# Output projection started before the second eviction, and the last result added and stored in two column halves

**Trace summary.** The page is one execution under the profiler, slowest core; times in us unless marked ns, Lnnn a source line. Parts: engine busy times, 40 slices in busy tenths (PEclk is TensorE's granted clock), DMA queues, the critical chain, the costliest instruction groups (busy, mean ns, idle before and its releaser), DMA issues.

```text
span 461.8 us, 9161 instructions
## 1 busy us (share of the span) xinstructions
PE 440.4 (95%) x3024; PEld 333.4 (72%) x3024; DVE 287.9 (62%) x845; ACT 296.8 (64%) x805; POOL 241.9 (52%) x414
## 2 busy tenths in 40 slices
PE   7877899899999999999999999999999999999994
PEld 7475887678776788669776777768767888577662
DVE  5589999264467789561478788933367969411222
ACT  4656563498957733797756953776868653696760
POOL 5473468849443366956048444974136138752230
PEclk9989899899999999999999999999999999999999
DMA  8889848021058159010147448200046050000033
GB/s 283 271 246 314 322 134 284 12 82 46 1 174 285 45 149 308 33 62 0 47 130 232 143 130 260 69 0 1 1 153 214 1 183 1 3 0 1 1 93 91
DMA packets 49619, 55.51 MB, mean 120 GB/s; under 512 B 2275, under 2 KB 35107, under 8 KB 49572
## 3 DMA queue, kind: packets, MB, share of 16 engines
q1 hardware_dynamic: 49572, 54.92, 37.6%
HBM read 46.46 MB, written 8.45 MB: 119 GB/s over the span
## 4 chain that ended last, share of the span: by engine, by line
PE 86%; DVE 5%; POOL 3%; ACT 3%; issue 1%; DMA 1%; DVEq 0%; ACTq 0%; POOLq 0%
PE gen L795 68%; PE attn L795 8%; PE gen L948 6%; PE gen L806 3%; POOL x_off L426 1%; DVE um L602 1%; DVE stat L534 1%; DMA x_in<-in_x 1%; POOL u_rs L448 1%; ACT x_in L665 1%; DVE ustat L568 1%; ACT n L665 0%; DVE xr L615 0%; PE gen L860 0%; ACT vf L662 0%
## 5 line engine op out<-in xcount | busy, mean ns | idle before, releaser
L492 POOL TENSOR_SCALAR prob<-prob,p_inv 128x256 f32<-128x256 f32 x128 | 61.0, 494 | 96.4 <-DVE p_inv L636 96.4
L631 DVE TENSOR_REDUCE neg_max<-attn 128x4 f32<-128x1024 f32 x32 | 39.0, 1219 | 61.4 <-PE attn L795 61.3
L763 ACT ACTIVATE prob<-attn,neg_max 128x256 f32<-128x256 f32 x128 | 58.9, 488 | 10.9 <-DVE neg_max L631 10.7
L795 PE MATMUL gen<-n,wk 128*128 128x256 f32 (+1 forms) x320 | 62.7, 344 | 0.0
L795 PE MATMUL gen<-wv,n 128*128 128x512 f32 x128 | 60.6, 596 | 0.0
L795 PE MATMUL gen<-vx,mb 128*128 128x129 f32 x384 | 54.4, 284 | 3.2 <-DVE mb L561 2.6
L795 PEld LDWEIGHTS gen<-n,wk 128*128 128x128 f32 x320 | 50.1, 194 | 7.7 <-issue 3.9
L795 PEld LDWEIGHTS gen<-vx,mb 128*128 128x128 f32 x384 | 49.9, 199 | 6.8 <-issue 3.8
L662 ACT ACTIVATE prob_t<-gen 128x512 f32<-128x512 f32 x64 | 37.9, 603 | 19.6 <-PE gen L948 19.2
L561 DVE SCALAR_TENSOR_TENSOR mb<-gen,mb 128x384 f32<-128x384 f32 x56 | 30.5, 552 | 26.5 <-PE gen L795 20.4
L662 ACT ACTIVATE um<-gen 128x258 f32<-128x258 f32 x64 | 24.9, 391 | 33.6 <-PE gen L795 32.8
(11 more groups left out here) (114 smaller groups left out, 831.8 us busy)
## 6 DMA issues: line engine op xcount, KB each, us to landing
kx_t<-in_ctx_t SPq DMA_DIRECT2D x16, 512.0 KB, 6.5
vx<-in_ctx SPq DMA_DIRECT2D x32, 256.0 KB, 6.4
mb<-m_rows SPq DMA_DIRECT2D x16, 512.0 KB, 4.7
xr<-in_x SPq DMA_DIRECT2D x8, 1024.0 KB, 5.3
x_in<-in_x SPq DMA_DIRECT2D x14, 512.0 KB, 4.9
out<-xr SPq DMA_DIRECT2D x8, 512.0 KB, 2.8
out<-xr SPq DMA_DIRECT2D x16, 256.0 KB, 3.4
xn<-in_x SPq DMA_DIRECT2D x2, 512.0 KB, 7.1
```

Of the source, the lines that this page charges most:

```text
L492: ins = pool.tensor_scalar(prob[:, b, s, u], prob[:, b, s, u], p_inv[:, b, j, u, i:i + 1], 1.0, ALU.mult, ALU.mult)
L631: dve.tensor_reduce(neg_max[:, b, j].rearrange("p u i -> p (u i)"), attn[n % 2][:].rearrange("p u (i k) -> p u i k", i=2), AX.X, ALU.max, ...
L763: ins = act.activation(prob[:, b, 2 * j + i, u], attn[n % 2][:, u, i * S:(i + 1) * S], ACT.Exp, bias=neg_max[:, b, j, u, i:i + 1], accum_o ...
L795: return pe.matmul(dst, lhs, rhs, start=first, stop=last, skip_group_check=True)
```

**Timings so far.**

| what | value |
|---|---|
| time, median of 3 runs | 463.97 us (461.82 to 464.65) |
| the profiled execution's own time | 463.59 us |
| its span | 461.8 us |
| TensorE matmul busy | 440.4 us (95%) |
| TensorE weight loads busy | 333.4 us (72%) |
| VectorE / ScalarE / GpSimd busy | 287.9 / 296.8 / 241.9 us |
| TensorE's share of the chain that ended last | 86% |

**Computes.**

```python
x = x + xattn(layernorm(x), ctx, ctx, ...)
h = layernorm(x)                       # the ffn is given h, so its residual is h too
# inside the ffn, b=16, t=256, n=64, d=512, 8 heads
for e in range(4):
    xm = layernorm(h[:, e*n:(e+1)*n])[..., :d // 2**e]
    q, k, v = xm @ q_w[:, :m].T + q_b, ...
attn_out = softmax(q k^T * d**-0.5) v
for e in range(4):
    m = d // 2**e
    out = attn_out[:, e*n:(e+1)*n, :m] @ o_w[:m, :m].T + o_b[:m]   # padded with zeros to 512
    outs.append(out + h[:, e*n:(e+1)*n])
x = x + concatenate(outs, axis=1)
```

**Patch.** Three things change. In part o.0, for every pair, the bias and the matmuls that need only `a0` are issued after the first eviction, and the one that needs `a1` waits for the second. In part o.1 of the last pair alone, the 512 columns are computed as two halves of 256, one after the other, the second into a PSUM bank of the attention scores, which is free by then; VectorE adds each half as it comes. The result of this part is stored in two DMAs of 256 columns, each issued after its own addition.

```diff
--- before.py
+++ after.py
@@ -258,6 +258,7 @@
         stored = [sem(f"stored{k}") for k in range(2)]
 
         bank_filled, attn_filled, early_filled = sem("bank_filled"), sem("attn_filled"), sem("early_filled")
+        half_filled, half_added = sem("half_filled"), sem("half_added")
         (x_var, x_scaled, x0_ready, xq_ready, xqt_ready, gpart_ready, gz_ready, abs_ready, ln_ready, m_ready, rows_ready, cols_ready,
          sel_ready, dec_ready, c_ready, u_ready, u_var, u_rstd, x1_ready, rs_ready, xn_ready, x12_ready, n_ready, k_ready, q_ready,
          v_ready, max_ready, exp_done, inv_ready, prob_ready, probt_ready, a_ready, o_added) = (
@@ -373,6 +374,12 @@
                 sp.dma_start(mb[k % NMB][:, :, 0:S], m_rows[p % 2][b * NH:(b + 1) * NH].partition_broadcast(P)).then_inc(mb_loaded[k % 4], 16)
 
             def st(p, k):
+                if k == 1 and p == PAIRS - 1:
+                    sp.wait_ge(half_added, 1)
+                    sp.dma_start(out_d[p, 0, 0:TE, :, 0:S], xr[p % 2][0:TE, 0:G:T, 0:S]).then_inc(stored[p % 2], 16)
+                    sp.wait_ge(o_added, 2 * p + k + 1)
+                    sp.dma_start(out_d[p, 0, 0:TE, :, S:D], xr[p % 2][0:TE, 0:G:T, S:D]).then_inc(stored[p % 2], 16)
+                    return
                 sp.wait_ge(o_added, 2 * p + k + 1)
                 parts = ((1, 0, P), (0, TE, P)) if k == 0 else ((0, 0, TE),)
                 for t, lo, hi in parts:
@@ -395,7 +402,7 @@
             for (what, *args), p in order("sync"):
                 steps[what](p, *args)
             for k in range(2):
-                sp.wait_ge(stored[k], 48 * (PAIRS // 2))
+                sp.wait_ge(stored[k], 48 * (PAIRS // 2) + 16 * (k == (PAIRS - 1) % 2))
 
         @block.gpsimd
         def _(pool):
@@ -636,12 +643,23 @@
                 dve.reciprocal(p_inv[:, b, j].rearrange("p u i -> p (u i)"), p_sum[:, b, j].rearrange("p u i -> p (u i)")).then_inc(inv_ready, 1)
 
             def o(p, k):
-                src = bank.filled(("o", k), p)
                 dve.wait_ge(x12_ready, 2 * p + 2)
                 e = 1 - k
-                for b in range(PB):
-                    dst = xr[p % 2][e * TE:(e + 1) * TE, b * T, 0:D >> e]
-                    ins = dve.tensor_tensor(dst, dst, src[b * TE:(b + 1) * TE, 0:D >> e], ALU.add)
+                parts = (slice(0, D >> e),)
+                if k == 1 and p == PAIRS - 1:
+                    parts = (slice(0, S), slice(S, D))
+                    dve.wait_ge(half_filled, 1)
+                    src = banks[JOB[("o", k), p] % NGEN]
+                else:
+                    src = bank.filled(("o", k), p)
+                for part in parts:
+                    if part.start:
+                        ins.then_inc(half_added, 1)
+                        bank.filled(("o", k), p)
+                        src = attn[0][:, 0]
+                    for b in range(PB):
+                        dst = xr[p % 2][e * TE:(e + 1) * TE, b * T, part]
+                        ins = dve.tensor_tensor(dst, dst, src[b * TE:(b + 1) * TE, part], ALU.add)
                 if k == 0:
                     for half in range(2):
                         w = P >> half
@@ -971,22 +989,32 @@
 
             def o(p, k):
                 dst = bank.free(("o", k), p)
-                pe.wait_ge(a_ready, 2 * p + 2)
                 weight_loaded(p, 3)
                 if p == 0:
                     pe.wait_ge(bias_ready, 1)
                     pe.wait_ge(dve_zeros, 1)
-                e = 1 - k
-                n = D >> e
-                mm(dst[:], ones_r[e][:], ob_r[:], True, False)
-                w = slice(e * P, (e + 1) * P)
-                inputs = [a0[:, w], a1[:, w], a23[:, 0], a23[:, 1]][0:C >> e]
-                for c, tokens in enumerate(inputs):
-                    ins = mm(dst[:, 0:n], tokens, wo[:, c, 0:n], False, c == len(inputs) - 1)
                 if k == 0:
+                    mm(dst[:], ones_r[1][:], ob_r[:], True, False)
+                    pe.wait_ge(a_ready, 2 * p + 1)
+                    mm(dst[:, 0:S], a0[:, P:2 * P], wo[:, 0, 0:S], False, False)
                     for b in range(PB):
-                        late = dst[:, S + b * P:S + (b + 1) * P]
-                        ins = mm(late, a0[:, S + b * P:S + (b + 1) * P], wo[:, 0, 0:P], False, True)
+                        late = slice(S + b * P, S + (b + 1) * P)
+                        mm(dst[:, late], a0[:, late], wo[:, 0, 0:P], False, True)
+                    pe.wait_ge(a_ready, 2 * p + 2)
+                    full(mm(dst[:, 0:S], a1[:, P:2 * P], wo[:, 1, 0:S], False, True))
+                    return
+                inputs = [a0[:, 0:P], a1[:, 0:P], a23[:, 0], a23[:, 1]]
+
+                parts = [(dst, slice(0, D))]
+                if p == PAIRS - 1:
+                    parts = [(dst, slice(0, S)), (attn[0][:, 0], slice(S, D))]
+                    pe.wait_ge(exp_done, 4 * PAIRS)
+                for half, part in parts:
+                    mm(half[:, part], ones_r[0][:], ob_r[:, part], True, False)
+                    for c, tokens in enumerate(inputs):
+                        ins = mm(half[:, part], tokens, wo[:, c, part], False, c == C - 1)
+                    if part.stop < D:
+                        ins.then_inc(half_filled, 1)
                 full(ins)
 
             def warm(p, n, step):
```

**Effect.** Run time went down by 0.6%.

The changed kernel took 460.71 us (median; 459.11 to 462.08) beside 463.91 us for the kernel before (461.82 to 464.65). The ratio is 0.994, with a 95% interval of 0.992 to 0.9959: a gain of 1.9 to 3.7 us. The profiled execution took 459.41 us, with a span of 457.6 us.

What follows compares the result with a forecast made beforehand. The kernel's end was taken as one serial chain; 1.1 us from the filled gap, 0.5 from the additions and 0.3 from the last store sum to 1.9 us, giving 462.1 us, range 460.4 to 463.9.

Steps and rivals of the forecast that it cites:

- TensorE's idle gap of 1.18 us before the output projection: Last pair: bias and six matmuls, about 1.1 to 1.2 us, fill TensorE's wait for the second eviction; 1.1 us earlier.
- two column halves cost TensorE nothing: Last projection part: eight more weight loads of 0.19 us fit beneath 256-column matmuls of about 0.22; stays near 3.9 us.
- the last additions shrink from 1.38 to 0.85 us: VectorE after the last matmul: two additions of 64x256 follow in place of 64x512, a gain of 0.5 us.
- the last store gains only 0.2 to 0.4 us: Kernel's end: the last store carries half the bytes, but stores of 512 or 256 KB both take about 3 us.
- nothing in the other seven pairs: Output projection of seven of eight pairs: the new order gives nothing, as other steps already fill the gap.
- the way to a slower time: Last part: sixteen weight-load-limited matmuls and a queued last store lose the gain and 0.8 us more, 464.8 us; slower by over 1% 0.02.

**Why the prediction was right, with one term too small.**

The main cause is shown. The kernel ends in a serial chain: the last value product, ScalarE's second eviction of it, the output projection, the last additions, the last store. The change took 2.34 us out of it. Call the first matmul of the last pair's value product the landmark, and the time from it to the end of the profiled execution the tail: it takes 15.29 us before and 12.95 us after. With the new order of the projection's first part (o.0) alone the tail was 14.16 us (-1.13), and with the two column halves of the last part alone 14.15 (-1.14); the two sum to 2.27.

The forecast was 462.1 us, a gain of 1.9 us. Measured were 460.71 us beside 463.91 (ratio 0.994, 0.992 to 0.9959): 3.2 us, with 1.9 to 3.7 in the interval. The tail and 0.15 us from the middle of the kernel make 2.5 us. The rest is not shown to be the change's; beside 35 other executions of the kernel before, with a median of 463.01 us, the same time would be 2.3 us lower.

- Forecast: TensorE's idle gap of 1.18 us before the output projection gets filled with work that needs only the first eviction, and the last part starts 1.1 us sooner. Right in mechanism: no wait is left in front of the bias matmul. The last part's first matmul started 1.28 us sooner (5.19 us after the landmark in place of 6.47), and since that part took 0.13 us longer, VectorE's last additions started 1.15 us sooner. With only the new order they start 9.25 us after the landmark, with only the halves 10.45, before 10.42.
- Forecast: two column halves cost TensorE nothing, since a weight load of 0.19 us fits beneath a 256-column matmul. With the halves alone, the last additions started 0.03 us later than before. Right. The 0.13 us by which the last part of the changed kernel is longer does not come from the halves: with the new order alone, the time from the last part's first bias matmul to the last additions was 4.06 us, and 3.98 with the halves alone, beside 3.95 before. So about 0.1 us goes with the new order; why is not shown.
- Forecast: the last additions shrink from 1.38 to 0.85 us. They did.
- Forecast: the last store gains only 0.2 to 0.4 us, "a store takes about 3 us to land whether it is 512 or 256 KB". Measured 0.66 us, and this is the term of the sum that was mis-sized. The medians compared unlike stores: the 512 KB one reads all 128 partitions, and in the kernel before 406 GB/s were moving while it ran (455.9 to 456.4 us); the 256 KB ones read 64 partitions, and the last of them moved at about 200 GB/s. At half the rate, half the bytes take the same time. For a store of fixed partitions the bytes do count: with the last part stored by one DMA of 256 KB and all else as changed, the closing stretch, from the end of the last addition to the end of the span, was 3.55 us, and with two of 128 KB 2.83. The Trainium skill, page "SBUF — State Buffer", section "Door 1: The DMA port swizzle", says that partitions 0 to 63 reach only 8 of the 16 DMA ports; it gives about 218 GB/s as the limit for them and 436 for all 128. The traces agree in the ratio and lie a little below the limits, with 198 to 202 GB/s from partitions 0 to 63 and 406 from all 128; no run changed only the partitions.
- Forecast: nothing in the other seven pairs, where other steps already lay in the gap. Nearly right: from the first projection of the first pair to the landmark took 319.37 us before, 319.22 with the whole change, and 319.36 with pairs 0 to 6 put back in the old order. The missing 0.15 us lies at pair 5, whose first bias matmul started just 0.14 us behind the end of the second eviction (365.38 us, and 364.25 + 0.99). TensorE starts just as far behind the eviction at the very end (451.44 us, and 450.31 + 0.99), so here too it had waited, for 0.15 us, which the row of waits does not show; with only the new order it starts 0.01 us before that eviction ends.
- Forecast of the way to a slower time: short matmuls limited by weight loads and a last store queued behind the first half's. Neither came. The first half's bytes were through 0.2 us before the last half's began.

The two profiled spans differ by 4.2 us, and 1.71 of that is no gain, as it lies before the first instruction that the change moves. With TensorE's instructions as before up to the last pair (the halves alone), the landmark came at 444.35 us; in the kernel before it had come at 446.51. In the kernel before and in the two late ones (old order in pairs 0 to 6, 446.82; one store, 446.63) the granted clock from 84 to 90 us was 0.72; in the three early ones it was 1.00.

**What to carry to other kernels.**

Look at the very end on its own: there nothing else fills a wait, and each 0.1 us taken from the chain of last eviction, last matmuls, last addition and last store comes off the time, while the same wait in the middle of the kernel cost nothing but for 0.15 us at one pair. Issue what needs only the first input before waiting for the second, and cut the last piece so that its addition and its store are small. Size the last store by its own bytes over the rate at which its own partitions were seen to move, not by a median over other shapes, and compare executions by their tails, since a difference of clock early in the span can be as large as the gain.

**What the runs showed of the hardware.**

- A store from partitions 0 to 63 moved at about 200 GB/s (198 to 202), where 406 GB/s were seen while a store of all 128 partitions ran. The DMA engines were about as busy in both (0.90 and 1.04), so their busy share does not tell the rate. Two of the last stores began to move bytes about 1.2 us after the start of their issue (issued 454.79, bytes from 456.05; 456.82, bytes from 458.05), and the span ended about 0.9 to 1 us after the last byte. Of the two sizes seen, only the stretch between changed with the bytes.
- In the profiled executions of the kernel before, the changed one and all four variants, TensorE sat idle for 1.93 or 1.94 us until 84.1 to 84.9 us. In the three where the wait ended last (84.62, 84.89 and 84.89 us, beside 84.08, 84.34 and 84.53) the granted clock then fell to 1.2 GHz (mean 0.72 from 84 to 90 us) and ten matmuls of the key projection took 3.30 us in the kernel before; in the others it stayed at 2.4 GHz and they took 1.91:

```profile
85.08 3.30 PE L795 MATMUL gen<-n,wk 128*128 128x128 f32 x10
85.00 1.91 PE L813 MATMUL gen<-n,wk 128*128 128x128 f32 x10
```

- From the end of that wait to the first bias matmul it took 42.52, 42.57 and 42.52 us in the three with the fall, and 40.90 in each of the others. The same wait for the same instructions thus cost 1.6 us more in some executions than in others, nearly all of the 1.71 us above; why it fell so is open. The Trainium skill, page "TensorE: Matmul & The Clock Gate", section "What's actually happening", says that the activity check behind the gate is free-running and isn't reset when a kernel starts. That would fit this, and no run here shows it.
